# A decoder layer on eight cores: feed-forward maxima by magnitudes and pairwise folds, a bf16 weight pass, a new order of all engines, and filler products at the start

**Profile.** The page is one execution under the profiler, slowest core; times in us unless marked ns, Lnnn a source line. Parts: engine busy times, 40 slices in busy tenths (PEclk is TensorE's granted clock), DMA queues, the critical chain, the costliest instruction groups (busy, mean ns, idle before and its releaser), DMA issues.

```text
span 102.2 us, 2416 instructions; the slowest of 8 cores (99.1 to 102.2 us)
## 1 busy us (share of the span) xinstructions
PE 84.4 (83%) x922; PEld 70.3 (69%) x922; DVE 77.9 (76%) x194; ACT 52.2 (51%) x99; POOL 30.8 (30%) x59
## 2 busy tenths in 40 slices
PE   0029699999999979999999998962999999953980
PEld 0019568887898958877878596941998997932650
DVE  3322550670989999998975899998999899999961
ACT  5051047387437555738769996693660554350100
POOL 6624048049797994204600020004000200000000
PEclk9999999999999999999999999999599999999679
DMA  1897999700000000000000000000000000000023
GB/s 51 141 279 203 328 311 327 220 0 0 0 6 0 6 0 0 6 0 0 6 0 3 0 6 0 0 0 6 0 0 0 0 0 10 0 0 0 0 96 109
DMA packets 4651, 5.41 MB, mean 53 GB/s; under 512 B 544, under 2 KB 4128, under 8 KB 4640
## 3 DMA queue, kind: packets, MB, share of 16 engines
q1 hardware_dynamic: 4640, 5.26, 18.3%
HBM read 4.73 MB, written 0.52 MB: 51 GB/s over the span
## 4 chain that ended last, share of the span: by engine, by line
PE 56%; DVE 22%; ACT 9%; DMA 5%; issue 4%; DVEq 1%; SPq 0%
PE psum L1021 26%; PE psum L1066 8%; PE psum L1127 6%; PE psum L1083 6%; DMA wqk_raw<-w_qk 5%; PE psum L1192 4%; ACT act_out L446 4%; DVE am L782 4%; DVE act_out L810 3%; PE psum L1026 2%; DVE qT L645 2%; ACT A L404 2%; PE psum L1092 2%; DVE act_out L669 1%; DVE hs L755 1%
## 5 line engine op out<-in xcount | busy, mean ns | idle before, releaser
L404 ACT ACTIVATE A<-psum 128x1024 f32<-128x1024 f32 x20 | 19.8, 1023 | 10.7 <-PE psum L1066 10.7
L269 POOL TENSOR_TENSOR rs<-ve,neg_half 128x1 f32<-128x1 f32 x12 | 8.0, 664 | 36.5 <-DVE ve L578 36.4
L1066 PE MATMUL psum<-qT,kT 32*128 32x256 f32 x160 | 12.4, 427 | 0.8 <-DVE qT L645 0.8
L282 POOL TENSOR_SCALAR_AFFINE_SELECT A<-A 128x1024 f32<-128x1024 f32 x8 | 9.2, 1158 | 10.2 <-ACT A L404 10.1
L1026 PE MATMUL psum<-ident,xn 128*128 128x128 f32 x24 | 5.3, 313 | 8.0 <-DVE xn L584 8.0
L1021 PE MATMUL psum<-xn1T,wqk 128*128 128x128 f32 x64 | 10.2, 317 | 1.3 <-ACT xn1T L385 1.3
L1021 PEld LDWEIGHTS psum<-xn1T,wqk 128*128 128x128 f32 x64 | 9.3, 226 | 2.3 <-ACT xn1T L385 1.7
L1021 PE MATMUL psum<-hs,diags 128*128 128x128 f32 (+1 forms) x84 | 10.3, 277 | 0.2 <-issue 0.2
L1021 PEld LDWEIGHTS psum<-hs,diags 128*128 128x128 f32 x84 | 9.8, 192 | 0.8 <-issue 0.8
L1026 PEld LDWEIGHTS psum<-ident,xn 128*128 128x128 f32 x24 | 3.2, 159 | 10.0 <-issue 6.6
L1021 PE MATMUL psum<-xn2T,ctxT 128*128 128x128 f32 x64 | 9.6, 308 | 0.5 <-ACT xn2T L421 0.5
(11 more groups left out here) (90 smaller groups left out, 151.6 us busy)
## 6 DMA issues: line engine op xcount, KB each, us to landing
act_out<-w_up SPq DMA_DIRECT2D x1, 1024.0 KB, 8.7
act_out<-w_down SPq DMA_DIRECT2D x1, 1024.0 KB, 12.9
x_in<-x SPq DMA_DIRECT2D x4, 128.0 KB, 5.0
wqk_raw<-w_qk SPq DMA_DIRECT2D x2, 256.0 KB, 5.0
ctxT<-ctx_cols SPq DMA_DIRECT2D x1, 512.0 KB, 10.7
ctxR<-ctx_rows SPq DMA_DIRECT2D x1, 512.0 KB, 11.1
out<-xn SPq DMA_DIRECT2D x4, 128.0 KB, 1.9
wv<-w_v SPq DMA_DIRECT2D x1, 256.0 KB, 6.6
```

Of the source, the lines that this page charges most:

```text
L269: pool.tensor_tensor(rs[n][:, t:t + 1], ve[n][:, t:t + 1], neg_half[:, t:t + 1], ALU.pow).then_inc(rstd_ready[n], 1)
L282: pool.affine_select(out=own, in_=own, compare_op=ALU.is_ge, fill=0.0, base=0, pattern=[[0, SIDE], [1, P]], channel_multiplier=-1).then_in ...
L404: act.activation(A[:, group(t, side) % RING, j, :], psum[:, 2 * buf:2 * buf + 2, :].rearrange("p a n -> p (a n)"), ACT.Square, scale=QSCAL ...
L1066: ins = pe.matmul(psum[:, bank + r, m * 2 * P:(m + 1) * 2 * P], kT[row:row + ROWS, j, m, :], qT[row:row + ROWS, t, m, :, :].rearrange("p e ...
```

**Timings so far.**

- time, median of three runs (lowest, highest): 103.55 us (103.36, 103.93)
- profiled execution, its own time: 103.96 us
- span of its slowest core, all cores: 102.2 us, 99.1 to 102.2
- TensorE busy: 84.4 us, 83%
- TensorE weight loads: 70.3 us, 69%
- VectorE busy: 77.9 us, 76%
- ScalarE busy: 52.2 us, 51%
- GpSimd busy: 30.8 us, 30%

**Reference program.**

```python
x = x + attn(layernorm(x), Wq, Wk, Wv, Wo)      # 16 heads, causal, weights (q.k/4)**2, normalised by their sum
x = x + (gelu(xn @ ctx.T) * (xn @ ctx.T)) @ ctx # 512 context rows
x = x + ffn(layernorm(x), w1, conv_w, conv_b, w2)

def act_quant(x):
    scale = 127.0 / jnp.clip(jnp.max(jnp.abs(x), axis=-1, keepdims=True), 1e-05)
    return jnp.clip(jnp.round(x * scale), -128, 127) / scale
def weight_quant(w):
    scale = 1.0 / jnp.clip(jnp.mean(jnp.abs(w)), 1e-05)
    return jnp.clip(jnp.round(w * scale), -1, 1) / scale
# ffn: h = bit_linear(x, w1)        256 -> 1024
#      h = silu(conv of 3 taps along the tokens, a filter and a bias for each of 1024 channels)
#      bit_linear(h, w2)            1024 -> 256; its act_quant needs max|h| over 1024 channels per token
```

**Patch.** For the feed-forward maxima ScalarE writes magnitudes of the hidden values into the buffer of the up product, and VectorE folds them pair by pair; only the last pair of the last window is still reduced directly. The third of three passes that quantise a weight matrix now reads and writes bf16. The pairs that TensorE convolves are divided anew over the windows: (none, 4, 3) becomes (2, 3, 4). The lists of all engines are ordered anew: the up products stand behind nearly all of attention and context, and GpSimd's diagonals are single steps among its masks. TensorE gets nine filler products at its start and six behind the first projections.

```diff
-    PE_PAIRS = ((), (0, 1, 2, 3), (0, 2, 3))
-    MAX_PARTS = (1, 1, 2)
-    ROW_PARTS = (1, 1, 2)
+    PE_PAIRS = ((1, 3), (0, 2, 3), (0, 1, 2, 3))
...
-    am = sb("am", [P, 2, L])
+    am = sb("am", [P, L])
...
+        def parts(w, first, count):
+            a, b = WINDOW[w]
+            return hs[:, first:first + count, a:b]
...
+            def magnitudes(w, i):                      # ScalarE
+                a, b = WINDOW[w]
+                act.wait_ge(silu_ready, PAIRS * w + i + 1)
+                act.activation(parts(w, 2 * i, 2), act_out[:, 2 * i:2 * i + 2, a:b], ACT.Abs).then_inc(abs_ready[w], 1)
...
-            def quantise_weights(w, step):             # VectorE, three passes
-                    dve.tensor_scalar(raw, raw, wscale[:, w:w + 1], 1.0, ALU.mult, ALU.min)
-                    dve.tensor_scalar(raw, raw, -1.0, MAGIC, ALU.max, ALU.add)
-                    dve.tensor_scalar(quantised(w), raw, -MAGIC, None, ALU.add)
+            def round_weights(w):
+                dve.wait_ge(wscale_ready, w + 1)
+                dve.tensor_scalar(raw_weights(w), raw_weights(w), wscale[:, w:w + 1], MAGIC, ALU.mult,
+                                  ALU.add).then_inc(weights_quantised[w], 1)
             def clip_weights(w, step):                 # was there, now used
                 if step == 1:
                     dve.tensor_scalar(quantised(w), raw_weights(w), -MAGIC, 1.0, ALU.add, ALU.min)
                 else:
                     dve.tensor_scalar(quantised(w), quantised(w), -1.0, None, ALU.max)
...
-            def hidden_max(w, u):
-                dve.tensor_reduce(am[:, u, a:b], act_out[:, n * u:n * (u + 1), a:b].rearrange("p f t -> p t f"),
-                                  AX.X, ALU.max, apply_absolute_value=True).then_inc(max_ready, 1)
+            def fold_pair(w, i):
+                dve.wait_ge(abs_ready[w], i + 1)
+                if i > 1:
+                    dve.wait_ge(folded[w], i - 1)
+                dve.tensor_tensor(parts(w, 0, 2), parts(w, 0, 2), parts(w, 2 * i, 2), ALU.max).then_inc(folded[w], 1)
+            def fold_to_one(w):
+                dve.wait_ge(folded[w], 2)
+                dve.tensor_tensor(parts(w, 0, 1), parts(w, 0, 1), parts(w, 1, 1), ALU.max).then_inc(folded[w], 1)
+            def max_of_last_pair(w):
+                a, b = WINDOW[w]
+                dve.wait_ge(silu_ready, PAIRS * (w + 1))
+                dve.tensor_reduce(hs[:, NF - 2, a:b], act_out[:, NF - 2:NF, a:b].rearrange("p f t -> p t f"), AX.X,
+                                  ALU.max, apply_absolute_value=True).then_inc(folded[w], 1)
+            def fold_last(w, folds, other):
+                dve.wait_ge(folded[w], folds)
+                if w > 0:
                     dve.wait_ge(max_in_psum, w)
+                dve.tensor_tensor(am[:, a:b], hs[:, 0, a:b], hs[:, other, a:b], ALU.max).then_inc(max_ready, 1)
...
+            def keep_warm(products, bank, after=None, operand=identb):
+                free(after)
+                for _ in range(products):
+                    pe.matmul(psum[:, bank, 0:P], operand[:, :], operand[:, :], start=True, stop=True)
...
             pe.wait_ge(consts_ready, 2)
+            keep_warm(9, 0, None, ones)
             pe.wait_ge(identb_ready, 1)
             pe.wait_ge(consts_ready, 9)
             norm1_transpose(0, 4, None)
             project(1, 0, 5, None)
             project(0, 0, 6, None)
+            keep_warm(6, 0, None)
             scores(0, 0, 0, None)
```

More of the change, by code:

```diff
@@ L181, in decoder_layer @@
         diag_ready, conv_in_psum = sem("diag_ready"), sem("conv_in_psum")
+        abs_ready, folded = each("abs_ready", WINDOWS), each("folded", WINDOWS)
         max_ready, max_in_psum, token_max_ready, token_max_clipped, token_scale_ready = (
@@ L283, in mask, with tap_diagonal @@
                                    pattern=[[0, SIDE], [1, P]], channel_multiplier=-1).then_inc(masked, 1)
[L285 to L292, removed]
+            def tap_diagonal(f, tap):
+                if f == DIAG_BLOCKS[0] and tap == 0:
+                    pool.wait_ge(conv_loaded, 32)
+                    pool.wait_ge(consts_ready, 3)
+                pool.tensor_tensor(diag(f, tap), ident[:, :], cw[:, f, tap:tap + 1].to_broadcast([P, P]),
+                                   ALU.mult).then_inc(diag_ready, 1)
             def norm(n, t):
@@ L321, in _ @@
             mask(1, 1)
-            tap_diagonals(0)
-            tap_diagonals(1)
-            rstd(1, 0)
[L325 to L334, removed]
+            tap_diagonal(0, 0)
+            tap_diagonal(0, 1)
+            tap_diagonal(0, 2)
+            tap_diagonal(1, 0)
+            tap_diagonal(1, 1)
+            mask(2, 0)
+            mask(2, 1)
+            tap_diagonal(1, 2)
+            tap_diagonal(2, 0)
+            tap_diagonal(2, 1)
+            tap_diagonal(2, 2)
+            tap_diagonal(3, 0)
+            tap_diagonal(3, 1)
+            tap_diagonal(3, 2)
+            tap_diagonal(4, 0)
+            rstd(1, 0)
+            tap_diagonal(4, 1)
+            tap_diagonal(4, 2)
+            tap_diagonal(5, 0)
+            tap_diagonal(5, 1)
+            tap_diagonal(5, 2)
+            tap_diagonal(6, 0)
+            tap_diagonal(6, 1)
+            tap_diagonal(6, 2)
+            tap_diagonal(7, 0)
+            tap_diagonal(7, 1)
+            tap_diagonal(7, 2)
             mask(3, 0)
             mask(3, 1)
+            rstd(1, 1)
+            rstd(2, 0)
+            rstd(1, 2)
             rstd(2, 1)
-            rstd(1, 2)
             rstd(1, 3)
@@ L484, in _ @@
             xn1T_copy(2, 5)
[L485 to L486 removed]
+            k_copy(1, 7)
+            k_copy(2, 4)
             square(1, 0, 1, 0)
             square(1, 1, 1, 1)
[L489 to L491 removed]
+            oT_copy(0, 5)
             square(1, 0, 0, 0)
             square(1, 1, 0, 1)
[L494 removed]
+            v_copy(1, 6)
+            v_copy(2, 5)
+            square(2, 0, 2, 0)
+            square(2, 1, 2, 1)
@@ L522, in _ @@
+            square(3, 0, 2, 0)
+            square(3, 1, 2, 1)
+            gelu(1, 0, 7)
+            oT_copy(3, 6)
+            gelu(1, 1, 5)
+            xn2T_copy(2, 0)
+            onT_copy(3, 2)
+            gelu(2, 0, 3)
+            gelu(2, 1, 6)
+            xqT_copy(0, 0)
+            xn2T_copy(3, 4)
+            xqT_copy(1, 2)
+            gelu(3, 0, 3)
+            gelu(3, 1, 7)
             centre_tap(0, 0)
             centre_tap(0, 1)
-            square(3, 0, 2, 0)
-            square(3, 1, 2, 1)
@@ L557, in _ @@
-            s2B_copy(1, 1)
-            s2B_copy(2, 2)
+            centre_tap(1, 2)
+            centre_tap(1, 3)
+            magnitudes(0, 2)
+            silu_of_product(0, 3, 6)
+            magnitudes(0, 3)
+            silu_of_product(1, 0, 0)
+            magnitudes(1, 0)
+            silu(1, 1)
+            silu_of_product(1, 2, 5)
+            magnitudes(1, 1)
+            magnitudes(1, 2)
+            xqT_copy(3, 4)
+            silu_of_product(1, 3, 1)
+            magnitudes(1, 3)
@@ L561, in _ @@
+            s2B_copy(0, 6)
+            silu_of_product(2, 0, 0)
+            magnitudes(2, 0)
+            silu_of_product(2, 1, 4)
+            magnitudes(2, 1)
+            silu_of_product(2, 2, 2)
+            magnitudes(2, 2)
+            silu_of_product(2, 3, 1)
+            s2B_copy(1, 3)
+            s2B_copy(2, 5)
         @block.vector
@@ L841, in _ @@
             moments(0, 2)
+            stats(0, 3)
             variance(0, 2)
-            stats(0, 3)
             moments(0, 3)
+            variance(0, 3)
             norm(0, 2)
-            variance(0, 3)
             norm(0, 3)
-            split_heads(1, 7)
+            split_heads(1, 6)
             sum_weights(0)
-            denominator(0, 5)
+            weight_mean(0, 6)
+            split_heads(2, 7)
+            round_weights(0)
+            denominator(0, 4)
             invert_denominator(0)
-            divide(0, 5)
-            add_attention(0, 5)
+            clip_weights(0, 1)
+            divide(0, 4)
+            sum_weights(1)
+            denominator(1, 5)
+            invert_denominator(1)
+            divide(1, 5)
+            add_attention(0, 4)
+            weight_mean(1, 7)
             stats(1, 0)
@@ L856, in _ @@
             variance(1, 0)
[L857 to L860, removed]
             norm(1, 0)
[L862 to L866, removed]
+            split_heads(3, 4)
             add_attention(1, 4)
             stats(1, 1)
+            round_weights(1)
             moments(1, 1)
+            clip_weights(1, 1)
             variance(1, 1)
-            quantise_weights(0, 2)
-            gate(0, 0, 6)
-            gate(0, 1, 7)
+            clip_weights(0, 2)
+            clip_weights(1, 2)
+            denominator(2, 6)
+            invert_denominator(2)
+            divide(2, 6)
+            gate(0, 0, 5)
             norm(1, 1)
-            weight_mean(1, 5)
-            quantise_weights(1, 0)
```

(140 more changed lines are left out.)

246 lines of the change are left out of this document (70 added, 176 removed).

**Estimate beforehand.** TensorE was taken to bound the kernel from 14 to 60 us, VectorE from 60 us. Minus 4 us at the start, minus 5 later and plus 2 to 4 were summed to about 4.5 less: 98.9 us, range 95.8 to 102.6.

**After the run.** Run time went down by 4.4%.

The changed kernel takes 99.23 us in the median, against 103.45 for the kernel before in the same comparison. The ratio is 0.9564, with a 95% interval of 0.9481 to 0.9648, so it is 3.5% to 5.2% faster. Three of its four runs lie between 98.56 and 99.69 us. Ratios leave out executions in which one half of the cores was over 1% slower than the other at a lower granted TensorE clock, or which lay over 1.5% above the kernel's best; here that is the fourth run, 111.32 us, with cores 4 to 7 at 0.82 to 0.90, and a further execution, outside the median, of 100.89 us. The forecast was 98.9 us. The profiled execution took 98.78 us, with a span of 97.1 us on its slowest core and 95.2 to 97.1 over the cores. Their mean granted clocks are 0.978 to 1.000, where the kernel before had 0.961 to 0.983.

A forecast was written before the change was run, and what follows sets the result against it.

The forecast's parts named there:

- TensorE runs at half pace at the start, and fillers end it: Until about 16 us: nine fillers from about 1.3 us restore full pace before the projections, winning some 4 us.
- the 1.8 us: Start: the part of the fillers' gain forecast on the first 16 projection products, which took 3.78 us.
- VectorE loses 7.5 us of work: VectorE: maxima, taps and weight passes together take 7.5 of 77.9 us less, about 5 in the stretch VectorE sets.
- The bf16 weight pass: VectorE's weight quantising: a bf16 pass replaces an f32 one of 1.6 us, minus 2 us for both matrices.
- The folds count by their busy time: VectorE's feed-forward maxima: 7.6 us of reductions become folds of about 6.0 us, counted as minus 1.6.
- The convolution on TensorE gives 2 to 4 us back: Late stretch: two more pairs add 5.4 us to TensorE, holes after 60 us absorb part, plus 2 to 4 us.
- The rival in which these 5.4 us meet a full TensorE: Fillers leave the start unchanged, added convolution meets a full TensorE: about 105 us; chance of any slower result 0.07.
- The sum: Whole kernel: minus 4 at the start, minus 5 later, plus 2 to 4 for TensorE, stated as about 4.5 us less.

**Why the prediction was right, and where its steps failed.**

The kernel before took 103.45 us and the changed one 99.23, a ratio of 0.9564; the forecast of 98.9 us, in a range of 95.8 to 102.6, held. The path to it held only in part.

**The main cause.** TensorE no longer waits in the middle of the kernel, and it works at full pace. From 14 to 75 us it stands still for 0.1 us on every core, in place of 4.1 on the slowest core before, and the slowest core's mean granted clock is 0.978 against 0.965. (Over the whole span it stands still for 9.9 us in place of 17.8, but 4.2 us of the difference are filler products.) Its other work takes 83.0 us in place of 84.4, although 5.2 us of convolution were added. Three parts carry this, each priced by undoing it in the changed kernel. Fillers: 2.1 us (101.46 us without them). Folds in place of direct maxima: 3.1 us (102.59 us with direct maxima). Two pairs of the first window convolved on TensorE and not by VectorE's taps: 3 to 4 us. With those pairs back on taps the kernel took 107.46 us in the median and 106.27 in the profiled run. Of the latter some 3 us are a hole between 30 and 40 us on the two slowest cores, before any step that was put back; the six other cores were 2.8 to 4.2 us longer than cores of the changed kernel that started alike. The convolution is what closes the late holes: with taps TensorE stood still for some 7 us between 65 and 79 us on every core, while without the fillers or with direct maxima it was busy for 60.9 of the 61 us from 14 to 75, as in the changed kernel.

The new lists have no gain of their own. With all of the old parts in them (and without fillers) the kernel took 109.08 us, 5.1% more than before. So the lists alone cost 5.3 us, and the parts, put into them, win 9.8. Nor have the folds a gain in the old lists (105.41 us, 1.5% more than before). Parts and lists were made for each other, and the prices of single parts are prices in the new lists only.

**TensorE runs at half pace at the start, and fillers end it: right in part, and its size was wrong.** The step said some 4 us, of which 1.8 on the first projections. Measured were 2.1 us. In the kernel before, the same fillers alone gave 1.3 us (102.71 us). On the slowest cores the first scores fell from 2.09 to 1.15 us and the values from 1.91 to 1.03. The projections came to full pace on four of the eight cores only (16 products in 2.05 us in place of 3.78); there the scores began at 9.70 to 10.12 us. On the other four the pace was lost again in the hole between the fillers and the projections, the scores began at 11.00 to 11.71 us, and these four are the slower ones (96.6 to 97.1 us against 95.2 to 95.7). As the time of the kernel is that of its slowest core, the 1.8 us were not won. Nor does every core run at half pace that long without fillers: on four of eight the scores took 1.15 us already. The page "TensorE: Matmul & The Clock Gate" of the Trainium skill says, in "What's actually happening", that the array runs at 1.2 GHz by default and at 2.4 GHz once it has been busy. The durations here agree (2.09 to 1.15 us for one set of scores), while the granted clock in the profile's rows reads 1.00 throughout the slow stretch without fillers.

**VectorE loses 7.5 us of work: it was 8.8, made up otherwise.** Folds 1.7 us (said 1.6) and taps 3.5 (said 3.8) came as forecast. The bf16 weight pass did not: 2 us were said for both matrices, and all weight passes together went from 8.6 to 8.2 us. The new pass takes 1.52 to 1.58 us on each of the eight cores, with a mask of GpSimd running beside it every time. The rest, about 3 us, was not in the sum at all; a part of it is other operations grown shorter in the new places, such as the second norm (558 to 426 ns for one).

**The folds count by their busy time: wrong.** They save 1.7 us of VectorE and are worth 3.1 us. What counts is that a reduction cannot begin before the last SiLU of its window. With direct maxima in the new lists TensorE waited 2.05 us for the last one, in place of 0.63, and the down products behind that wait ran at a granted clock of 0.77 on the slowest core, 185 ns for one against 133. On one core the clock stayed full, and the last products still began 2.7 us later, counted from the first scores, than with folds, so the waits are the larger part.

**The convolution on TensorE gives 2 to 4 us back: wrong.** Its busy time came as forecast (10.3 to 15.5 us, 5.2 more; 5.4 were said), but nothing of it was given back. The sum had 3.8 us won on VectorE's taps and 2 to 4 us lost again on TensorE, together close to nothing; measured is a gain of 3 to 4 us for the two together. The added products lie where TensorE would wait for VectorE in any case, and they keep its clock up: with the taps put back the next diagonal products began about 2.2 us later and took 4.26 to 5.37 us in place of 2.9. The rival in which these 5.4 us meet a full TensorE, for 105 us, is thereby ruled out.

**The sum.** Minus 4, minus 5 and plus 2 to 4 make minus 7 to minus 5, or 96.5 to 98.5 us, and not "about 4.5 us less"; the forecast of 98.9 us lies outside its own terms. Two readings in it were also off. ScalarE saves four centre taps and not eight (ten before, six after). And 277 ns is the mean length of a single overlapping record of diagonal products; the 84 of them take 10.3 us together, two for each product, so a product of 128 columns costs about 245 ns. That a start too large, a convolution counted as a cost, folds too small and a sum not carried through met near the right time is chance.

**Not settled.** The new share of the convolution in the old lists was not run, nor the first window by taps in lists planned for it; the 3 to 4 us hold for these lists, where the added taps stand ahead of tile 2's up product. The bf16 pass and the new spacing of GpSimd's steps were not taken back by themselves either.

**What to carry to other kernels.**

Where two engines bound a stretch together, ask of a piece of work not what it costs the engine that takes it, but what that engine would do meanwhile: 5 us more on TensorE made this kernel faster, since they took 3.5 us off VectorE ahead of a step that TensorE waited for, and filled that wait, behind which it would have run at a lower clock. A part that wins in one order of steps can lose in another (folds: 3.1 us won in the new one, 1.6 lost in the old), so judge a part and its order together: here the prices of the parts add up to 8 to 9 us, close to the 9.8 that they win together in the new lists, and say nothing of the 5.3 that the lists themselves cost. Read the start on every core and not on the slowest alone. Here the slowest core made it look as if a faster projection were worth nothing, while on four others it started the scores about 1 to 2 us earlier.

**What the runs showed of the hardware.**

VectorE's weight passes over 2048 elements and GpSimd's masks take turns by whole instructions. From the timeline of the changed kernel:

```profile
37.90 1.23 DVE L704 TENSOR_SCALAR w_dn_q<-act_out 128x2048 bf16<-128x2048 f32 x1
...
38.00 3.58 POOL L285 TENSOR_SCALAR_AFFINE_SELECT A<-A 128x1024 f32<-128x1024 f32 x2 [1.94 <-ACT A L421]
...
39.10 1.53 DVE L707 TENSOR_SCALAR w_up_q<-w_up_q 128x2048 bf16<-128x2048 bf16 x1
...
40.55 1.57 DVE L707 TENSOR_SCALAR w_dn_q<-w_dn_q 128x2048 bf16<-128x2048 bf16 x1
```

Masks elsewhere take 1.09 us each. Here the first lasts 2.09 us, from 38.00 to 40.09, about as long as if it had begun when the VectorE pass before it ended (37.90 + 1.23 = 39.13), and the second lasts 1.54, to 41.58. The first bf16 pass ends 0.54 us after the first mask (39.10 + 1.53 = 40.63), and the second pass 0.54 us after the second mask (40.55 + 1.57 = 42.12). An estimate from these rows is 0.54 us for the pass alone; the rest of its 1.5 us would be the wait. The Trainium skill's page "SBUF — State Buffer" says in "SBUF: two separate sides" that VectorE, in a mode that uses two ports, and GpSimd share a pair of ports under an exclusive lock, and that the one which comes second blocks for the whole instruction; the trace agrees. The Trainium skill's page "VectorE: DVE Perf Modes" has 693 ns for such a bf16 pass, in "The perf-mode tier table". No run here has one without a mask beside it.

A hole on TensorE can cost more than its length. After 7.1 us of holes the granted clock was 0.50 to 0.59, and 24 diagonal products took 5.22 us in place of 2.9 (4.26 to 5.37 us over the eight cores). After a wait of 2.05 us it was 0.77 and down products took 185 ns in place of 133, but on another core of the same execution they ran at full pace behind the same wait. At the start, products took twice their later time while the profile's granted clock read 1.00, with the fillers too (16 projections in 3.77 us on core 5, 2.05 us on core 0), so the duration of a known form, not that row alone, tells the pace there.
